# A graph layer's edge loop in turns of eight groups, its one-hot products bunched, and the node one-hots made from turned offsets

**Profiler page.** How to read it: one execution, slowest core, us unless ns; L and a number is a source line. 1 busy time by engine, 2 the same in 40 slices (tenths; PEclk the granted TensorE clock), 3 DMA queues, 4 the chain that set the end, 5 groups by cost and what they waited for, 6 DMA issues and landing times.

```text
span 1833.1 us, 75782 instructions
## 1 busy us (share of the span) xinstructions
PE 1704.0 (93%) x27174; PEld 1329.0 (72%) x27174; DVE 1367.1 (75%) x2803; ACT 765.8 (42%) x1451; POOL 1354.6 (74%) x1420
## 2 busy tenths in 40 slices
PE   3399999999999999999999999999999999999977
PEld 2377777777777777777777777777777777777766
DVE  7778878777777777777777777777777777777764
ACT  6445444443443443344344434434443443443311
POOL 7677777777777777777777777777777777777762
PEclk9599999999999999999999999999999999999965
DMA  8234344334443333443443343333333333333311
GB/s 210 55 91 93 89 92 89 88 81 85 86 81 86 87 82 81 88 84 81 88 87 81 81 88 84 81 85 91 81 81 88 84 81 87 86 83 81 81 38 36
DMA packets 233287, 155.89 MB, mean 85 GB/s; under 512 B 147545, under 2 KB 211277, under 8 KB 233083
## 3 DMA queue, kind: packets, MB, share of 16 engines
q1 hardware_dynamic: 162520, 76.34, 18.1%
q10 hardware_dynamic: 26096, 56.21, 10.5%
q0 software_dynamic: 44640, 22.94, 10.2%
HBM read 148.45 MB, written 6.78 MB: 85 GB/s over the span
## 4 chain that ended last, share of the span: by engine, by line
POOL 57%; issue 20%; PE 17%; DVE 1%; DMA 1%; ACT 1%; POOLq 1%; SPq 0%; ACTq 0%; DVEq 0%
POOL f_x L551 57%; PE ps L879 7%; PE ps L853 3%; PE ps L860 3%; PE ps L838 1%; PE ps L932 1%; DMA xr<-in_x 1%; PE ps L861 1%; DVE f_oh L1069 1%; PE ps L840 1%; POOLq L590 0%; ACT q L645 0%; PE ps L866 0%; POOLq L594 0%; DVE qr L390 0%
## 5 line engine op out<-in xcount | busy, mean ns | idle before, releaser
L551 POOL DMA_INDIRECT f_x<-in_x,f_src x1395 | 1330.9, 954 | 437.8 <-issue 420.7
L879 PE MATMUL ps<-qf,qr 125*128 125x320 bf16 x3360 | 732.5, 308 | 43.3 <-DVE f_sel L1075 43.2
L1113 DVE TENSOR_TENSOR q<-ps,f_sa 128x1008 f32<-128x1008 f32 x522 | 606.0, 1203 | 8.2
L879 PE MATMUL ps<-qr 125*128 125x320 bf16 x1680 | 517.4, 308 | 0.0
L879 PEld LDWEIGHTS ps<-qf,qr 125*128 125x128 bf16 x3360 | 330.8, 100 | 181.3 <-issue 28.5
L692 ACT ACTIVATE f_th<-f_sc 128x6 f32<-128x6 f32 x261 | 53.7, 206 | 782.0 <-DVE f_sc L1094 782.0
L853 PE MATMUL ps<-q,f_x 128*32 128x84 f32 (+1 forms) x12528 | 352.5, 247 | 18.5 <-DVE q L1113 16.5
L853 PEld LDWEIGHTS ps<-q,f_x 128*32 128x32 f32 x12528 | 273.9, 110 | 103.4 <-issue 70.8
L1090 DVE TENSOR_TENSOR f_prod<-ps,f_x 128x198 f32<-128x198 f32 x261 | 94.4, 362 | 275.1 <-DMA f_x<-in_x,f_src 183.8
L860 PE MATMUL ps<-wz,f_z 128*126 128x32 f32 x2088 | 283.0, 280 | 0.0
L860 PEld LDWEIGHTS ps<-wz,f_z 128*126 128x126 f32 x2088 | 254.0, 192 | 8.4 <-issue 1.1
(11 more groups left out here) (125 smaller groups left out, 958.5 us busy)
## 6 DMA issues: line engine op xcount, KB each, us to landing
q<-source_places ACTq DMA_DIRECT2D x168, 320.0 KB
f_rows<-edge_relation SPq DMA_DIRECT2D x261, 144.0 KB
f_rhs<-q_table SPq DMA_DIRECT2D x1560, 9.2 KB
f_x<-in_x,f_src POOLq DMA_INDIRECT x1395
f_rows<-edge_window_row SPq DMA_DIRECT2D x261, 48.0 KB
f_src<-in_src_cols SPq DMA_DIRECT2D x256, 3.0 KB, 1.9
q_table<-q SPq DMA_DIRECT2D x5, 643.1 KB
out<-qr SPq DMA_DIRECT2D x5, 280.0 KB
```

The costliest lines, as they stand in the source:

```text
L551: return nc.gpsimd.indirect_dma_start(into, None, table, bass.IndirectOffsetOnAxis(ap=index, axis=0))
L879: last = nc.tensor.matmul(table_ps[o % HOTS], f_hot[:, o % HOTS, t * P:(t + 1) * P], x3[a][:, t * HW:(t + 1) * HW], start=(n == 0), stop=( ...
L1113: nc.vector.tensor_tensor(f_w[:, k % 2, chunks, 1:NB + 1, :], vq_ps[k % 2][:, chunks, 0:NB].rearrange("p c (b o) -> p c b o", o=1).broadca ...
```

**Starting point.**

- time, median of 3 runs: 1831.47 us (1827.54 to 1831.6)
- the profiled execution: time, span: 1834.95 us, 1833.1 us
- TensorE matmul busy: 1704.0 us (93%)
- VectorE busy: 1367.1 us (75%)
- GpSimd busy: 1354.6 us (74%)
- ScalarE busy: 765.8 us (42%)
- mean granted clock of TensorE: 0.948

**Reference program.**

```python
x = h[src]; y = h[dst]; c = w_comp[etype]
xb = jnp.einsum('ei,bio->ebo', x, weight)
msg = jnp.einsum('eb,ebo->eo', c, xb)
x_hat = x @ A1_w.T + A1_b
y_hat = y @ A2_w.T + A2_b + rel_emb[etype]
a = jnp.tanh(jax.nn.relu(jnp.sum(x_hat * y_hat, axis=-1) / sqrt(32)))
nei = jax.ops.segment_sum(a[:, None] * msg, dst, num_segments=N)
curr = h[src[last_e]] @ self_loop_weight        # last_e: the last edge of each node
h_new = jnp.where((in_deg > 0)[:, None], nei + curr, 0)
out = layernorm(h + relu(h_new))
```

**Change tried.** The loop runs in turns of eight groups (`SLOTS` 8, row buffers `RS` 4) with six chunks made by TensorE (`TAKEN`) instead of six with four. A chunk's 30 table matmuls stand together in one group's place of TensorE's program, in three groups of four, instead of 20 in each. Z takes three banks, which all groups use in changing order, instead of two pairs; the bank that comes free makes three for the table sums. The one-hot of each edge's node in its window is made by VectorE from offsets that are turned once before the loop (`f_loc`), instead of six transposes on TensorE a group. The weights' first and second part are four and two chunks (or two and four) instead of three and three. The subtractions of the split of x move from GpSimd, ahead of its gathers, to VectorE, behind the first two groups. The loops of the path for other inputs, which does not run here, are unrolled.

```diff
-    SLOTS = 6
-    RS = 3
+    ZBANK = 4
+    SLOTS = 8
+    RS = 4
-    TAKEN = (0, 1, 3, 4)
+    TAKEN = (0, 1, 2, 4, 5, 6)
-    LEAD = 5
-    CYCLE = 3
+    LEAD = 4
+    CYCLE = 4
     HOTS = 2
+    SUMS = 3
+    TABLE_PIECES = (((LEAD, 0, 30),), ((LEAD, 0, 30),), ((LEAD, 0, 30),), ())
-        f_last = sb("f_last", [P, NCH], F32)
+        f_edge = sb("f_edge", [P, 2, NCH], BF16)
+        f_last = f_edge[:, 0, :]
+        f_loc = f_edge[:, 1, :]
+        f_s = sb("f_s", [P, FC, WIN], BF16)
-        z_ps = [ps[0:2], ps[2:4]]
+        z_part = [((0, ZBANK), (ZBANK, FC)), ((0, FC - ZBANK), (FC - ZBANK, FC))]
-        table_ps = [ps[6 + k][:, 0:HW] for k in range(2)]
+        table_ps = [ps[b][:, 0:HW] for b in (3, 6, 7)]
+        def z_at(k, c):
+            flat = (k % 2) * FC + c
+            return ps[flat // ZBANK], (flat % ZBANK) * ZC
...
@@ gpsimd, ahead of its loop
-                pool.wait_ge(tables, TABLES * 16)
-                for part in range(2):
-                    for n in range(SPIECE):
-                        leave_x(n, part)
@@ tensor, ahead of the loop
+            pe.wait_ge(e_row_made, CPP)
+            pe.wait_ge(const, 7)
...
-                    last = nc.tensor.transpose(ps[n][:, (a - n * LBANK) * EP:(a - n * LBANK + 1) * EP], e_last[:, a * P:(a + 1) * P], ident[0:EP, 0:EP])
+                    for v, rows in enumerate((e_last16, e_row16)):
+                        last = nc.tensor.transpose(turned_ps[n][:, v, a - n * LBANK, 0:EP], rows[:, a * P:(a + 1) * P], ident16[0:EP, 0:EP])
@@ tensor, lookup
-                for c in range(FC):
-                    last = nc.tensor.transpose(s_ps[k % 2][:, c, :], f_oh[QP:QP + WIN, k % 2, c * P:(c + 1) * P], ident16[QP:QP + WIN, QP:QP + WIN])
@@ tensor, scatter
-                if not first:
-                    pe.wait_ge(z_copied, 2 * g - 2)
+                if not (peel and k < 1):
+                    pe.wait_ge(z_copied, 2 * g)
+                if not (peel and k < 2):
                     pe.wait_ge(h_copied, g - 1)
@@ tensor, turn
-                        for ahead, first, stop in (((LEAD - 1, HT, 3 * HT),), ((LEAD, 0, 2 * HT),), ((LEAD - 1, 2 * HT, 3 * HT), (LEAD, 0, HT)))[k % CYCLE]:
+                        for ahead, first, stop in TABLE_PIECES[k % CYCLE]:
@@ vector
+            def chunk_hot(g):
+                nc.vector.tensor_tensor(f_s[:], f_loc[:, bass.ds(g * FC, FC)].rearrange("p (c o) -> p c o", o=1).broadcast_to([P, FC, WIN]),
+                                        iota_r[:, QP:QP + WIN].rearrange("p (o n) -> p o n", o=1).broadcast_to([P, FC, WIN]), ALU.is_equal).then_inc(chunk_hots, 1)
...
-                                               scalar=0.0, in1=s_ps[k % 2], op0=ALU.max, op1=ALU.mult).then_inc(sa_ready, 1)
+                                               scalar=0.0, in1=f_s[:], op0=ALU.max, op1=ALU.mult).then_inc(sa_ready, 1)
...
+            def leave_x(n, part):
+                cols = slice(n * NT * D // SPIECE, (n + 1) * NT * D // SPIECE)
+                dve.wait_ge(x_split, SPIECE * part + n + 1)
+                nc.vector.tensor_tensor(x_rest[n], xr[:, cols] if part == 0 else x_rest[n], x3[part][:, cols], ALU.subtract).then_inc(x_left, 1)
@@ vector, turn
+                        chunk_hot(g)
...
                         spread(g, k)
+                        if peel and k < 2:
+                            for n in range(SPIECE):
+                                leave_x(n, k)
```

More of the change, by code:

```diff
@@ L118, in build @@
     SPIECE = 2
-    HCOL = FC * (CK + SPAIR)
-    HWCOL = HC * ZC
+    HCOL = FC * CK
+    HWCOL = ZBANK * ZC
+    EPP = 88
+    GU = 10
+    RU = 5
     GC = 125
@@ L127, in build @@
     assert SLOTS % RS == 0 and SLOTS % 2 == 0 and 0 < LASTC <= FC and PLACES <= P and KL <= P and R < QP and QW_ROWS >= WIN and N == NPART * NT == GC * NT and E == GC * GN and N % ZB == 0 and NT % QB == 0 and NT % HB == 0
-    assert QROW <= P and SLOTS % 2 == 0 and HSPAN == 2 * NPART * TB and SLOTS <= ENDG <= 2 * SLOTS and NTAKEN % VR == 0 and NTAKEN % HOTS == 0 and SLOTS % CYCLE == 0 and all(k % CYCLE < 2 for k in TAKEN) and 3 * NTAKEN == 2 * SLOTS
+    assert QROW <= P and SLOTS % 2 == 0 and HSPAN == 2 * NPART * TB and SLOTS <= ENDG <= 2 * SLOTS and NTAKEN % VR == 0 and NTAKEN % HOTS == 0 and NTAKEN % SUMS == 0 and SLOTS % CYCLE == 0 and all(k % CYCLE < 3 for k in TAKEN) and 4 * NTAKEN == 3 * SLOTS and 3 * HT == 30
     assert HCOL + GWIN <= 512 and HWCOL + D <= 512 and HW <= 512
+    assert 2 * FC == 3 * ZBANK and 2 * LBANK * EPP <= 1024 and EP <= EPP
     assert EP <= P and EFULL == EP - 1 and EQ <= EFULL and NT % 2 == 0
@@ L184, in build @@
         f_src = sb("f_src", [P, SLOTS, FC], I32)
-        f_last = sb("f_last", [P, NCH], F32)
-        f_last_turned = f_last[:].rearrange("p (q a) -> p a q", a=CPP)
+        f_edge = sb("f_edge", [P, 2, NCH], BF16)
+        f_edge_turned = f_edge[:].rearrange("p s (q a) -> p s a q", a=CPP)
+        f_last = f_edge[:, 0, :]
+        f_loc = f_edge[:, 1, :]
+        f_s = sb("f_s", [P, FC, WIN], BF16)
         f_offi = sb("f_offi", [PLACES, NG], I32)
@@ L235, in build @@
         e_down = acc[0:EP, 3 * EW + 1:4 * EW + 1]
-        e_last = acc[0:EP, 4 * EW + 1:5 * EW + 1]
+        e_last16 = acc[0:EP, 4 * EW + 1:4 * EW + 1 + EW // 2].bitcast(BF16)
         bases = sb("bases", [1, BROW * NG], I32)
@@ L269, in build @@
         ps = [psum(f"ps{i}", [P, 512], F32) for i in range(8)]
-        z_ps = [ps[0:2], ps[2:4]]
+        z_part = [((0, ZBANK), (ZBANK, FC)), ((0, FC - ZBANK), (FC - ZBANK, FC))]
         vq_ps = [ps[4 + k][:, 0:FC * CK].rearrange("p (c k) -> p c k", c=FC) for k in range(2)]
-        s_ps = [ps[4 + k][:, FC * CK:FC * (CK + SPAIR)].bitcast(BF16).rearrange("p (c n) -> p c n", c=FC)[:, :, 0:WIN] for k in range(2)]
         h_ps = [ps[4 + k][HP:HP + D, HCOL:HCOL + GWIN] for k in range(2)]
         hw_ps = [ps[2 * k][0:PLACES, HWCOL:HWCOL + D] for k in range(2)]
-        table_ps = [ps[6 + k][:, 0:HW] for k in range(2)]
+        table_ps = [ps[b][:, 0:HW] for b in (3, 6, 7)]
+        turned_ps = [ps[n][:].bitcast(BF16)[:, 0:2 * LBANK * EPP].rearrange("p (s a q) -> p s a q", s=2, a=LBANK) for n in range(-(-CPP // LBANK))]
         e_set = sem("e_set")
@@ L294, in build @@
         picked = sem("picked")
+        chunk_hots = sem("chunk_hots")
         chosen = sem("chosen")
@@ L668, in _ @@
                 width = min(LBANK, CPP - n * LBANK)
-                nc.scalar.copy(f_last_turned[:, n * LBANK:n * LBANK + width, :], ps[n][:, 0:width * EP].rearrange("p (a q) -> p a q", a=width)).then_inc(last_copied, 1)
+                nc.scalar.copy(f_edge_turned[:, :, n * LBANK:n * LBANK + width, :], turned_ps[n][:, :, 0:width, 0:EP]).then_inc(last_copied, 1)
             act.wait_ge(high_turned, 1)
@@ L697, in copy_z @@
                     act.wait_ge(weighed, g - 1)
-                for h in range(2):
-                    nc.scalar.copy(f_z[:, k % 2, :, h * HC:(h + 1) * HC, :].rearrange("p b c n -> p c b n"),
-                                   z_ps[k % 2][h][:, 0:HC * ZC].rearrange("p (c b n) -> p c b n", c=HC, b=JB + 1)).then_inc(z_copied, 1)
+                for lo, hi in z_part[k % 2]:
+                    bank, at = z_at(k, lo)
+                    nc.scalar.copy(f_z[:, k % 2, :, lo:hi, :].rearrange("p b c n -> p c b n"),
+                                   bank[:, at:at + (hi - lo) * ZC].rearrange("p (c b n) -> p c b n", c=hi - lo, b=JB + 1)).then_inc(z_copied, 1)
             def copy_h(g, k, first):
@@ L740, in _ @@
             with act.Else():
-                for n in range(SPIECE):
-                    split_x(n, 1)
                 def turn(i, groups, peel, end):
@@ L755, in turn @@
                             hot(i, k + LEAD, peel, end)
-                        if peel and k == 0:
+                        if peel and 1 <= k <= 2:
                             for n in range(SPIECE):
-                                split_x(n, 2)
+                                split_x(n, k)
                 turn(0, SLOTS, True, False)
@@ L837, in lookup, with scatter @@
                     for a in range(3):
-                        nc.tensor.matmul(vq_ps[k % 2][:, c, :], f_oh[:, k % 2, c * P:(c + 1) * P], f_rhs[:, k % RS, c, a, :], start=(a == 0), stop=(a == 2))
-                for c in range(FC):
-                    last = nc.tensor.transpose(s_ps[k % 2][:, c, :], f_oh[QP:QP + WIN, k % 2, c * P:(c + 1) * P], ident16[QP:QP + WIN, QP:QP + WIN])
+                        last = nc.tensor.matmul(vq_ps[k % 2][:, c, :], f_oh[:, k % 2, c * P:(c + 1) * P], f_rhs[:, k % RS, c, a, :], start=(a == 0), stop=(a == 2))
                 last.then_inc(vq_ready, 1)
-            def scatter(g, k, first):
-                if not first:
-                    pe.wait_ge(z_copied, 2 * g - 2)
+            def scatter(g, k, peel):
+                if not (peel and k < 1):
+                    pe.wait_ge(z_copied, 2 * g)
+                if not (peel and k < 2):
                     pe.wait_ge(h_copied, g - 1)
```

(52 more changed lines are left out.)

1 line of the change is left out of this document (removed).

**Outcome.** Run time went down by 1.6%.

The changed kernel takes 1800.57 us (median, 1800.09 to 1801.41) against 1831.53 us for the kernel before, beside it on the same chip: a ratio of 0.9836, 95% interval 0.9819 to 0.9853, 31 us less. The profiled execution has a span of 1798.4 us, against 1833.1.

What follows compares the result with a forecast made beforehand. GpSimd's gathers were taken to bound the loop: starting 5 us earlier, 1,329 x 1.253 = 1,665 us, ending at 1,736 against 1,781, 45 us less with the tail unchanged; forecast 1787 us, range 1773 to 1812.

Steps and rivals of the forecast that it cites:

- this mechanism: In the loop, GpSimd's row gathers set the pace; 30 fewer at 1.253 us each give 38 us less.
- The term: TensorE's pace in the loop: 2.5 more products and six fewer transposes give 6.2 to 6.3 us a group, below 6.58.
- The start: Ahead of the loop: subtractions on VectorE, first scatter done before the prefetch ends at 70.5 us, loop's gathers 5 us earlier.
- The gathers' pace: GpSimd's time for each gather in the loop: 0.948 us plus 0.305 of issue, 1.253 us together.
- the part behind the last gather: The tail of the kernel after GpSimd's last gather, claimed to stay as it was.
- The strongest way to the other side: TensorE's bunched products make scatters wait, 0.5 us a group over 6.3; TensorE limits at 6.8, about 1,845 us; slower 0.05.
- what the transposes were worth: Six transposes a group taken off TensorE in the loop, counted as 0.31 us a group by their busy time.

**Why the prediction was right, and by what it was off.**

The main cause. GpSimd's gathers of source rows set the pace before and, by a small margin, after. Each takes 0.944 us and 0.305 of issue. The change leaves 1,329 of them in the loop instead of 1,359, 18 because TensorE makes 186 chunks instead of 168 and 12 because two groups more are fetched ahead of it. The stretch from the loop's first gather to its last went from 1706.3 to 1671.7 us, 34.6 of the 34.7 us between the two spans (31 us between the medians). Behind 126 us no gap before a gather is longer than 0.33 us, so nothing that GpSimd waits for can have set that stretch. With 31 gathers more left out, and nothing else changed, the kernel took 1767.35 us against 1800.57. The forecast of 1787 us, in a range of 1773 to 1812, had this mechanism and this side. It had too much of it: 31 us came where 44 were forecast, and the chance of 0.92 for a faster kernel was too sure if a change under 2% counts as the same.

TensorE had to keep below 6.58 us a group, which is what 42 gathers take for eight groups. It was put at 6.2 to 6.3 us with 2.5 products more and six transposes less; it is 6.32. The term is right, and it leaves little. With one gather fewer a turn GpSimd, at 51.2 us a turn against TensorE's 50.6, still had no pause and 33 of 39 us came. With TensorE's products made wider, so that it took 52.5 us a turn, the last gather began 11 us earlier and the part behind it was 14 us longer: there TensorE ended last.

The start was mis-sized by 6.1 us. The prediction had the first scatter done before the prefetch of eight groups ends at 70.5 us, so that the loop's gathers begin there. They began at 76.64 us, behind the first scatter, 1.0 us later than before where 5 us earlier was forecast. One half of that step held: without GpSimd's subtractions VectorE's first one-hots took 0.75 us instead of 12.69. With the subtractions put back on GpSimd, and ScalarE's copies of the split put back with them, the kernel took 1808.51 us, 8 more; there the loop's gathers began 13.4 us later, 9.1 of them because ScalarE's tanh stood behind a copy that waits for GpSimd, and 4.3 in one VectorE operation beside a subtraction.

What the step left out is ScalarE. The offsets are turned ahead of the loop together with the last-edge marks, and the four copies that bring both into a bf16 tile took 13.5 us instead of 3.0; with 0.7 us more for a longer fill, 0.3 for another copy and some 1.5 us from earlier work, the clearing of the accumulator, for which VectorE waits, ended 12.8 us later, at 67.3 instead of 54.6. So the 12 us won beside GpSimd were spent beside ScalarE. With the tile in fp32 and all else the same the copies took 5.9 us, the loop's first gather came at 72.68 us, 4.0 earlier, and the kernel took 1793.54 us, 7 less. The other 2.2 us of the 6.1 stand without these copies too, 1.4 of them because two gathers of the prefetch then ran beside VectorE's subtractions, 1.87 and 1.43 us instead of 0.94.

The Trainium skill, "ScalarE: Activation LUTs", section "What ACT_TABLE_LOAD costs", gives an activation one element a cycle, 0.833 ns, for fp32 and bf16 alike. For the four copies into the turned tile the trace does not agree: 870 elements took 4.03 us, 4.6 ns each, into bf16 places 36 bytes apart, and 1.78 us, 2.0 ns each, into fp32 places 72 bytes apart; the measurement decides. The copy behind them, 3,528 elements into places side by side, took 3.12 us, 0.88 ns each, near that figure of the Trainium skill.

The gathers' pace was mis-sized by 7.4 us. Taken was 1.253 us each, from the middle of the trace before; over the changed loop it is 1671.7 / 1328 = 1.259, and over the whole loop before it was 1706.3 / 1358 = 1.256 too. Above 0.944 + 0.305 the durations add up to 12 us, 2.3 of them in the first ten gathers, beside the subtractions that VectorE now does (1.81, 1.86 and 1.43 us instead of 0.94), and the pauses to 1 us. The rest of the 12 us is spread over some 110 gathers of 0.96 to 1.15 us; why these are slower was not tested.

With 6.1 that is 13.5 us by which the last gather came later than the forecast had it. That nearly the same stands between 1787 and 1800.57 us is in part chance. The forecast read the end of the gathers before off a transfer that was issued at 1778.26 and landed at 1781.3, but the last gather began at 1782.0, so 1.6 us of gain were left out; the part behind the last gather, taken as unchanged, became 1.0 us shorter; and the profiled execution before was 3.4 us longer than the median, so that the spans lie 34.7 us apart and the medians 31.

That VectorE and GpSimd hold each other up shows three times: the one-hots at 12.69 us beside GpSimd's subtractions, VectorE's 0.29 us operation at 4.59 with them back, and the gathers at 1.8 us beside VectorE's subtractions. The Trainium skill, "SBUF — State Buffer", section "SBUF: two separate sides", says that the two share a pair of ports, and that an operation of VectorE in a two-port mode or with two inputs in SBUF, or one of GpSimd, whichever starts first, holds it for the whole instruction. The first two agree with that: both VectorE operations ended within 0.6 us of the end of GpSimd's subtractions. What slows the gathers was not tried apart.

The strongest way to the other side was bunches of 30 products that make scatters wait for VectorE or ScalarE, 1,845 us. It did not come: over the whole span TensorE stood 39.3 us before scatters for VectorE's weights, 17.5 us for ScalarE's copy of h, at most 0.5 at a time, and 4.1 us, once, for the copy of the shared banks of Z; 0.2 us a group in all, not 0.5, and 6.32 us a group holds them while rows are in stock. With 0.24 us a group more for TensorE, in wider products, the kernel still took 1803.43 us, against 1801.04 for the changed kernel on the same chip.

What the prediction did not see is what the transposes were worth. It counted them as 0.31 us of TensorE a group. But the gain of a loop of eight groups was only to be had without them: with six put back in every group the kernel took 2070.53 us, slower than before the change. 48 instructions without work in the same place gave 2004.24 us. Both refetch the loop in every turn (286 and 276 instruction packets, against 24). That the changed loop stayed just short enough is luck as far as the prediction goes; it had no term for it. The Trainium skill, "Runtime: NRT & Kernel Launch", section "Instruction fetch mechanics", says that instructions come in blocks of 16 KiB, 256 instructions, that TensorE holds 2,048 of them, and that a taken branch to a block outside the current window of two makes execution wait for a fetch. The traces agree with the size of a block, as 262 packets moved 4.3 MB, 16.4 kB each, in 30 turns, and with the wait: the stalls are 2.0 to 3.7 us with the transposes, two in most turns, and 3.2 to 4.5 us with the waits, one in a turn. They do not agree with a window of two blocks, for the changed loop of 1,679 instructions branched back 30 times without a fetch, nor with a room of 2,048, for a loop of 1,727 was fetched again; the measurement decides.

**What to carry to other kernels.**

Where one engine's count of equal operations sets the pace, multiply the count that is left in the loop by the time of one, and check the next engine's pace against it; a margin of 4% held here, one of 1% (one gather fewer a turn) still did, and with none (wider products) the other engine ended last. Which of two near paces is the limit is read from the pauses of the one and from the part behind its last operation; the shares of the chain can mislead, as the 81% for TensorE did. Before a loop is unrolled further, look at the packets of the instruction queue: as long as they stay at a few dozen for the whole run the loop is held, and some 50 instructions too many cost 11% here, so an instruction taken out can be worth much more than its engine time. Work moved ahead of the loop is free only if its engine is not the one that the first iteration waits for, and a strided copy into a 2-byte tile there can cost more than twice one into 4 bytes.

**What the runs showed of the hardware that was not expected.**

- TensorE's loop of a turn with 804 matmuls and as many weight loads, 1,679 instructions by a count in the trace, was held; with 48 wait instructions more (1,727), or with 852 matmuls and weight loads (1,775), it was brought again in every turn, 8.4 and 8.7 packets of 16 kB. Whether the number decides, or where the loop begins in a block, was not tested. The cost is 204 us / 30 = 6.8 us a turn for the first and 270 / 30 = 9.0 for the second, of which 8 x 0.25 = 2.0 are the transposes' own time. TensorE's turn itself grew by more, from 50.6 us while rows are in stock to 60.1 and 61.6 on the mean, as its margin to the gathers' 52.5 went first. The stalls of a turn are 3.8 and 5.0 us of that on the mean; most of the rest is the granted clock, which falls behind a stall. It was 0.50 from 861 to 869 us, behind the stalls before 858 and 862 us in the kernel with the transposes. From 300 to 1,700 us it was 0.91 with the transposes, 0.90 with the longer loop and 0.98 in the changed kernel, between full speed, 2.4 GHz, and stretches at 1.2, where the matmuls of a placement took 0.42 us instead of 0.27.
- ScalarE's strided copy from PSUM costs by what it writes: 4.03 us for 870 elements into bf16, 1.78 into fp32, and 0.98 for 435 from and into fp32 in the kernel before. Whether it is the 2 bytes or the 36 bytes between them was not tried apart.
- 0.24 us a group more for TensorE, 63 us of its time, cost 2.4 us; 31 gathers, 39 us of GpSimd's time, were worth 33.
- A gather takes 0.944 us on the median in the changed kernel and its variants, but 12 of the loop's took over 0.96 us with the wider products, 113 in the changed kernel and 164 with one gather fewer a turn. Of those behind 100 us in the changed kernel, 66% ran beside VectorE's short operation that makes the placement factors (L1141), against 14% of the others. That is a coincidence in time; no run tests it.
